# Graph attention: the wait for a batch's rows moved to the end of VectorE's iteration, and the last two batches written out

**Trace summary.** How to read it: one execution, slowest core, us unless ns; L and a number is a source line. 1 busy time by engine, 2 the same in 40 slices (tenths; PEclk the granted TensorE clock), 3 DMA queues, 4 the chain that set the end, 5 groups by cost and what they waited for, 6 DMA issues and landing times. The chain is left out here.

```text
span 6725.4 us, 99397 instructions
## 1 busy us (share of the span) xinstructions
PE 4840.6 (72%) x16882; PEld 2857.6 (42%) x16882; DVE 4477.8 (67%) x11778; ACT 2889.8 (43%) x11603; POOL 4622.4 (69%) x4896
## 2 busy tenths in 40 slices
PE   9977777777777757777775777775767777676676
PEld 4445555443434434444443444443444444333333
DVE  5145555655555578888887888886888888555554
ACT  3310000000000057888875888885788887000000
POOL 0057777767777727777766777776777776677776
PEclk9987877878777778888787888877887778767777
DMA  6444444433333345555544555554555553333333
GB/s 204 159 133 118 119 119 119 118 106 105 106 105 105 106 133 142 141 145 142 145 120 127 146 140 146 141 144 144 136 143 144 141 144 104 107 112 112 112 112 104
DMA packets 422180, 865.33 MB, mean 129 GB/s; under 512 B 104045, under 2 KB 246406, under 8 KB 421578
## 3 DMA queue, kind: packets, MB, share of 16 engines
q0 software_dynamic: 231328, 637.39, 34.7%
q1 hardware_dynamic: 151344, 184.21, 8.4%
q10 hardware_dynamic: 38906, 37.37, 1.8%
HBM read 756.50 MB, written 102.08 MB: 128 GB/s over the span
## 5 line engine op out<-in xcount | busy, mean ns | idle before, releaser
L614 POOL DMA_INDIRECT rows_a<-table,rows_src x2460 | 2354.1, 957 | 887.3 <-issue 529.1
L765 PE MATMUL ps<-rows_a,hot_a 128*128 x4992 | 1968.9, 513 | 767.5 <-DMA rows_a<-table,rows_tile_a 326.1
L1914 ACT ACTIVATE rows_a<-rows_a,ex_a 128x64 f32<-128x64 f32 x9600 | 2324.0, 337 | 0.0
L1977 PE MATMUL ps<-rows_a,hot_a 128*128 128x260 f32 x4920 | 1816.5, 489 | 157.2 <-DVE agg L1826 141.6
L712 DVE TENSOR_TENSOR agg<-agg,ps 128x256 f32 (+1 forms) x2496 | 1046.6, 419 | 1290.0 <-PE ps L765 1251.6
L765 PEld LDWEIGHTS ps<-rows_a,hot_a 128*128 128x128 f32 x4992 | 1061.3, 244 | 1592.7 <-DVE agg L712 812.1
L669 POOL DMA_INDIRECT rows_a<-table,rows_tile_a x1500 | 1420.6, 947 | 456.9 <-issue 239.5
L1826 DVE TENSOR_TENSOR agg<-agg,ps 128x260 f32 x2496 | 1039.6, 417 | 320.9 <-PE ps L1977 131.3
L1977 PEld LDWEIGHTS ps<-rows_a,hot_a 128*128 128x128 f32 x4920 | 973.8, 229 | 451.0 <-issue 345.3
L669 POOL DMA_INDIRECT rows_a<-table,row x782 | 741.5, 948 | 238.4 <-issue 139.1
L2067 ACT ACTIVATE root_a<-mv_a,eps 128x1 f32<-128x1 f32 x49 | 14.4, 295 | 976.1 <-DVE mv_a L2090 976.1
(11 more groups left out here) (338 smaller groups left out, 4137.9 us busy)
## 6 DMA issues: line engine op xcount, KB each, us to landing
dstt_a<-dloc_dram SPq DMA_DIRECT2D x156, 512.0 KB
own_a<-table SPq DMA_DIRECT2D x4608, 1.0 KB
table<-ob SPq DMA_DIRECT2D x48, 1024.0 KB, 4.4
rows_a<-table,rows_src POOLq DMA_INDIRECT x2460, 2.8
rows_a<-table,rows_tile_a POOLq DMA_INDIRECT x1500, 2.8
table<-ob_n SPq DMA_DIRECT2D x98, 130.0 KB, 2.9
rows_a<-table,row POOLq DMA_INDIRECT x782, 2.8
x_dram<-cur ACTq DMA_DIRECT2D x1, 6400.0 KB
```

What stands on the lines that cost most here:

```text
L614: nc.gpsimd.indirect_dma_start(out=rows[:, n % ring, 0:width], out_offset=None, in_=table, in_offset=bass.IndirectOffsetOnAxis(ap=index[:, ...
L765: nc.tensor.matmul(ps[n % banks][:, 0:width], hot[:, m % nbuf, j, :], mine[n % 4], start=True, stop=True).then_inc(step_done, 1)
L1914: ins = nc.scalar.mul(a, a, ex[:, k % GV, s, h:h + 1])
L1977: nc.tensor.matmul(ps[j % banks][:, 0:W4], hot[:, j, :], step_rows(k, j), start=True, stop=True).then_inc(step_done, 1)
```

**Starting point.**

| what | value |
|---|---|
| time, median of 3 runs | 6728.84 us (6727.85 to 6730.99) |
| profiled execution, its own time | 6727.24 us |
| its span | 6725.4 us |
| busy: PE, DVE, ACT, POOL | 4840.6, 4477.8, 2889.8, 4622.4 us |
| granted TensorE clock, mean | 0.792 of full speed |

**Task.**

```python
def _gat_layer(h, W, al, ar, src, dst, residual):
    feat = (h @ W).reshape(N, H, D)
    el = jnp.sum(feat * al[None], axis=-1)
    er = jnp.sum(feat * ar[None], axis=-1)
    e = jax.nn.leaky_relu(el[src] + er[dst], NEG_SLOPE)
    m = jax.ops.segment_max(e, dst, num_segments=N)
    m = jnp.where(jnp.isfinite(m), m, jnp.zeros_like(m))
    ex = jnp.exp(e - m[dst])
    den = jax.ops.segment_sum(ex, dst, num_segments=N)
    a = ex / jnp.maximum(den[dst], jnp.asarray(1e-09, ex.dtype))
    msg = a[:, :, None] * feat[src]
    out = jax.ops.segment_sum(msg, dst, num_segments=N)
```

**Change tried.** In the first KG - 2 iterations VectorE's `logit_parts` of batch k + 2 moves from behind the sum of step 10 to behind the sum of step 15; it is left out there for the last batch. TensorE's order in these iterations is as it was. The last two batches are written out: in iteration KG - 2 `logit_parts` of the last batch comes behind the sum of step 2, the links of its chain each one or two sums apart, and `factor` ahead of step 12; TensorE makes all of `er_of_edges` of the last batch behind step 0. The last iteration has the sums, with the second half of its one-hots behind the sum of step 1 as before. What is computed is the same.

```diff
--- before.py
+++ after.py
@@ -1845,48 +1845,73 @@
                 growth(0)
                 logit_parts(1)
                 acc = accs(0, 0)
-                for k in range(KG):
-                    n = k + 1 if k + 1 < KG else None
+                for k in range(KG - 2):
+                    n = k + 1
                     rescale(k, acc[0])
                     accumulate(k, 0, acc[0])
-                    if n:
-                        within_rows(n)
+                    within_rows(n)
                     accumulate(k, 1, acc[1])
                     one_hots(k, 1)
                     accumulate(k, 2, acc[2])
-                    if n:
-                        across_rows(n)
+                    across_rows(n)
                     accumulate(k, 3, acc[3])
                     acc = accs(k, 1)
                     accumulate(k, 4, acc[0])
                     accumulate(k, 5, acc[1])
-                    if n:
-                        tops(n)
+                    tops(n)
                     accumulate(k, 6, acc[2])
                     accumulate(k, 7, acc[3])
-                    if n:
-                        one_hots(n, 0)
+                    one_hots(n, 0)
                     acc = accs(k, 2)
                     accumulate(k, 8, acc[0])
                     accumulate(k, 9, acc[1])
-                    if n:
-                        edge_sums(n)
-                        logits(n)
+                    edge_sums(n)
+                    logits(n)
                     accumulate(k, 10, acc[2])
-                    if n and n + 1 < KG:
-                        logit_parts(n + 1)
                     accumulate(k, 11, acc[3])
-                    if n:
-                        growth(n)
+                    growth(n)
                     acc = accs(k, 3)
                     accumulate(k, 12, acc[0])
-                    if n and n + 1 < KG:
-                        edge_hots(n + 1)
+                    edge_hots(n + 1)
                     for j in range(13, 16):
                         accumulate(k, j, acc[j - 12])
-                        if j == 14 and n:
+                        if j == 14:
                             first = accs(n, 0)
+                    if n + 1 < KG - 1:
+                        logit_parts(n + 1)
                     acc = first
+
+                k, n = KG - 2, KG - 1
+                rescale(k, acc[0])
+                one_hots(k, 1)
+                accumulate(k, 0, acc[0])
+                accumulate(k, 1, acc[1])
+                accumulate(k, 2, acc[2])
+                logit_parts(n)
+                accumulate(k, 3, acc[3])
+                acc = accs(k, 1)
+                within_rows(n)
+                accumulate(k, 4, acc[0])
+                across_rows(n)
+                accumulate(k, 5, acc[1])
+                tops(n)
+                accumulate(k, 6, acc[2])
+                edge_sums(n)
+                logits(n)
+                accumulate(k, 7, acc[3])
+                one_hots(n, 0)
+                growth(n)
+                for q in (2, 3):
+                    acc = accs(k, q)
+                    for j in range(4):
+                        accumulate(k, q * 4 + j, acc[j])
+                rescale(n, accs(n, 0)[0])
+                for q in range(4):
+                    acc = accs(n, q)
+                    for j in range(4):
+                        accumulate(n, q * 4 + j, acc[j])
+                        if q * 4 + j == 1:
+                            one_hots(n, 1)
                 after.dve_last(dve)
 
             @block.scalar
@@ -1990,34 +2015,43 @@
                 turn_carries(0)
                 turn_tops(0)
                 factor(0)
-                for k in range(KG):
-                    n = k + 1 if k + 1 < KG else None
+                for k in range(KG - 2):
+                    n = k + 1
                     sums(k, 0, 1)
-                    if n:
-                        turn(n)
-                        er_of_edges(n, 0, er_rows(n, 0))
+                    turn(n)
+                    er_of_edges(n, 0, er_rows(n, 0))
                     sums(k, 1, 3)
-                    if n:
-                        turn_ends(n)
+                    turn_ends(n)
                     sums(k, 3, 4)
-                    if n:
-                        er_of_edges(n, 1, er_rows(n, 1))
+                    er_of_edges(n, 1, er_rows(n, 1))
                     sums(k, 4, 6)
-                    if n:
-                        turn_carries(n)
+                    turn_carries(n)
                     sums(k, 6, 7)
-                    if n:
-                        er_of_edges(n, 2, er_rows(n, 2))
+                    er_of_edges(n, 2, er_rows(n, 2))
                     sums(k, 7, 8)
-                    if n:
-                        er_of_edges(n, 3, er_rows(n, 3))
+                    er_of_edges(n, 3, er_rows(n, 3))
                     sums(k, 8, 9)
-                    if n:
-                        turn_tops(n)
+                    turn_tops(n)
                     sums(k, 9, 15)
-                    if n:
-                        factor(n)
+                    factor(n)
                     sums(k, 15, 16)
+
+                k, n = KG - 2, KG - 1
+                sums(k, 0, 1)
+                for q in range(4):
+                    er_of_edges(n, q, er_rows(n, q))
+                sums(k, 1, 4)
+                turn(n)
+                sums(k, 4, 5)
+                turn_ends(n)
+                sums(k, 5, 6)
+                turn_carries(n)
+                sums(k, 6, 7)
+                turn_tops(n)
+                sums(k, 7, 12)
+                factor(n)
+                sums(k, 12, 16)
+                sums(n, 0, 16)
                 after.pe_last(pe)
         c.close()
```

**Effect.** About level: a run takes 0.14% more time than it did.

The kernel after the change takes 6739.91 us (median of 32 runs, 6733.39 to 6743.58), the kernel before in the same comparison 6730.10 us (32 runs, 6725.46 to 6733.64). The ratio is 1.0014 with a 95% interval of 1.0008 to 1.0019: about 10 us slower, where 18 us less were forecast. The profiled execution of the kernel after has a span of 6731.6 us, 6.2 us more than before.

What follows compares the result with a forecast made beforehand. The prediction took GpSimd's gathers to set the pace in attention stages, with VectorE held back by its wait for rows. It summed 3 x (5.5 + 0.5) = 18 us, 6728.8 - 18 = 6711 us, range 6702 to 6722 us.

Steps and rivals of the forecast that it cites:

- The first iteration gains 5.5 us: First iteration of an attention stage: the 5.88 us wait behind step 10 becomes about 0.3 us at the end, gaining some 5.5 us.
- What is won once is kept: Third stage: waiting for rows only 5 times, VectorE runs at its own pace and should keep its first iteration's 5.5 us.
- the strongest way to the other side: End-of-iteration wait stalls rescale and first sums: 0.3 us in some 150 iterations, 45 us, about 6755 us; over 0.2% slower: 0.06.
- GpSimd sets the pace, and VectorE needs a little less: Attention stages: gathers of 0.95 us plus 0.30 us gaps make 20 us per 16-step batch; VectorE needs a little less.
- The written-out last pair gains 0.5 us per stage: Last two batches: last exp and GpSimd's share move forward, VectorE waits for TensorE between links; 0.5 us won per stage.

**Why the prediction was wrong.**

**The cause of the outcome.** The kernel became 0.14% slower (ratio 1.0014, 1.0008 to 1.0019) because the wait for a batch's rows is itself work for VectorE's queue: eight semaphore instructions, 0.097 us apart, then `logit_parts` itself, 0.8 us from the sum ahead of it, though the rows have landed long before. Behind step 10 this held up the rest of the iteration by only 0.4 us; between the last sum of an iteration and the next rescale it adds 0.65 us. In the third stage that makes each iteration 0.25 us longer. With the move alone the kernel was slower in the same ratio, 1.0014 (1.0004 to 1.0023). With the same waits put once more, already met, at the end of each iteration of the kernel before, it was slower by 54 us (1.0081). With the waits of the changed kernel taken from the end and put behind the 2.28 us operation of `edge_hots`, it was faster than before (0.9989, 0.9980 to 0.9998). In that run the rescale still came 0.20 us later behind the last sum than before the change: of the 0.65 us the operation makes 0.20 and the wait 0.45, near the 0.49 us by which the same waits, put there once more and met, delayed the rescale.

**Where the 0.65 and the 0.4 come from.** Means over iterations 1 to 48 of the third stage, counted from one rescale to the next. The sums of steps 0 to 10 keep their times to 0.03 us, so TensorE's share of the chain, which waits for `logit_parts`, was not delayed. After the change the sum of step 11 starts 0.54 us earlier, but that of step 12 only 0.40 us: the register load for the next four sums waits in the same queue, and from it to the sum of step 12 it is 0.92 us in both kernels. (The changed kernel's timeline names TensorE as what that sum waited for, at 5098.25 us for instance; but its product was done 0.33 us before, and the queue's own instructions ended last.) The sum of step 15 is 0.40 us earlier too, and the next rescale 0.25 us later. From that sum to the rescale it is 0.99 us and was 0.34.

**"The first iteration gains 5.5 us" was right in its mechanism, and a little too high.** The three first iterations became 3.9, 4.9 and 5.2 us shorter, 14.1 us for 16.5. In the second stage's the wait for rows went from 5.88 to 0.36 us, as forecast; but the iteration without its wait was put at 18.8 us, and the operation at its end started only after 19.4 us.

**"What is won once is kept" was the step that failed.** The forecast took VectorE's own length of an iteration as the same wherever the wait stands, let the third stage keep what its first iteration wins, and charged the wait at the end once, with 0.3 us. The cost of the wait's instructions at the end, a term that it put at nothing, comes in every iteration: 0.17 and 0.11 us in the first two stages, 0.25 us in the third, 25.3 us over 144 iterations against the 14.1 us won. The profile before had the sign of it. `logit_parts` had 0.34 us of idle time put down to "issue", not to the rows, in iterations of the third stage, and the wait list counted 47 such times beside the 5 for rows. The prediction did name, as the strongest way to the other side, a loss of 0.3 us at the end of each of some 150 iterations, because the wait would stall rescale and the first sums. That was the right place, and 0.11 to 0.25 us the size that came. But it gave only 0.06 to a time over 0.2% slower, and took the loss as something that might happen, where the instructions of the wait had to be paid in any case.

**"GpSimd sets the pace, and VectorE needs a little less" was true of two stages of three, and only just.** Before the change the iterations of the first two stages, 19.86 and 19.92 us, were as long as the gathers of a batch, 19.9 us (1.2605 us from one gather to the next in the first stage, 15.77 gathers per batch). The wait list counts 29 and 35 waits for rows there; 25 and 31 of them lie in iterations 1 to 48, and only 10 and 16 of these are longer than 0.4 us, where the instructions of the wait alone take 0.34. What goes beyond 0.34 us adds up to 6 and 10 us. In the third stage the gathers had the same pace, but VectorE took 20.09 us: its own loop was the longer one before the change. After it no iteration behind the first ones waits for rows, and the first two stages take 20.03 us while the gathers of a batch take 19.93: VectorE's loop had become the longer one there too. That the loss in these stages is smaller, 0.17 and 0.11 us against 0.25, fits the waits for rows that went, 6 and 10 us, in direction and rough size (the losses are 4 and 7 us less than in the third stage); it was not tried apart.

**"The written-out last pair gains 0.5 us per stage" was wrong but small.** The last three iterations together changed by 0.0, -0.9 and +0.5 us in the three stages. With that pair alone changed the kernel took the time of before, ratio 0.9999 (0.9990 to 1.0008). The iteration with the links of the chain one sum apart is 0.7 to 1.2 us longer: VectorE waits for TensorE between the links, 0.49 us ahead of the first maximum, for instance, and it now holds `logit_parts` too. The iteration ahead of it, which no longer holds it, is 1.5, 1.8 and 0.15 us shorter. That these are what evens out was read from the two traces, not tried apart.

**What to carry to other kernels.**

A wait on many semaphores is paid for by its instructions even when all are met: read the idle time named "issue" ahead of the operation, count the semaphores, and place the wait where the engine is busy with a long operation and its queue is free (2.28 us here, against 0.42 us of a sum). When a wait is moved, compare what stands behind it in both places: one on the loop's own chain costs in every iteration, while what it saves in ties to a producer may be saved once. And when two engines run within 0.2 us of one another, a gain against one of them soon meets the other.

**What the runs showed of the hardware.**

A semaphore instruction for two semaphores took 0.05 us by its record, but they followed one another at 0.097 us. A register load for four sums took 0.34 us, and from its start to that of the next sum it was 0.92 us. Gathers did not all take 0.95 us: some 70 of 2460 took over 1.1 us, the longest 1.58 us before the change and 1.69 us after it, and all together took about 17 us more than at 0.95 us each before the change, 26 us after it, and 30 us with the waits behind `edge_hots`, where the first two stages went at the gathers' pace. The gap between them stayed at 0.30 us in all three. Why they grew when VectorE's work shifted against them was not tried.
